# Second layer of a slot-gathered MLP with the activations as weights, third layer as three VectorE products

## What was changed

Layer 2 is turned round: the five hidden tiles (128 x 80) are the weights and W2 moves, 160 columns, so that the result lies with slots on partitions and has 160 hidden values and a constant 1 on the free axis. Rows of W3 are picked for each slot by one matmul from the gathered features (whose ninth entry is 1 for the pipeline that a slot uses) and copied by ScalarE. Each of the three results is one VectorE instruction: ReLU by `max`, product with the picked row, and sum. The gathered masks, the second ReLU on ScalarE, the third layer's matmuls, its bias and its turn go. The weights' one load becomes 21 loads, put after the other input loads, 14 of which turn columns of W3 and its biases into rows.

```diff
+            sp.dma_start(w2_of[:, :, 0:P], halves(F_MAIN, F_MAIN_REM)).then_inc(ld_ffn, 16)
+            sp.dma_start(w2_of[:, :, P:GE], halves(F_MAIN_REM, F_REM_MAIN)).then_inc(ld_ffn, 16)
+            sp.wait_ge(ffn_zeroed, 1)
+            sp.dma_start(w2_low[:, :, 0:P], halves(F_REM_MAIN, F_REM)).then_inc(ld_ffn, 16)
+            for k in range(4):
+                r = slice(BLK * k, BLK * (k + 1))
+                sp.dma_start(w2_low[r, k // 2, P:GE], ffn[r, F_REM + BLK * k:F_REM + BLK * (k + 1)]).then_inc(ld_ffn, 16)
+            for m in range(2):
+                row = slice(NFEAT * m + NFEAT - 1, NFEAT * (m + 1))
+                for o, q in ((0, 0), (1, 1), (2, 1)):
+                    main, low = F_W3 + BLK * q + 2 * o + m, F_W3 + 2 * BLK + 2 * o + m
+                    r = slice(BLK * (2 * q + m), BLK * (2 * q + m + 1))
+                    sp.dma_start(w3_rows[row, o, 0:P], ffn[:, main:main + 1].rearrange("p o -> o p"), allow_slow_non_contiguous=True
+                                 ).then_inc(ld_ffn, 16)
+                    sp.dma_start(w3_rows[row, o, P:GE], ffn[r, low:low + 1].rearrange("p o -> o p"), allow_slow_non_contiguous=True
+                                 ).then_inc(ld_ffn, 16)
+                sp.dma_start(w3_rows[row, :, GE:GE + 1], ffn[m:m + 5:2, F_B3:F_END].unsqueeze(0), allow_slow_non_contiguous=True).then_inc(ld_ffn, 16)
...
-            a.activation(hid1[:, 0:4, :], ps_hid, ACT.Relu).then_inc(relu1, 1)
-            act.wait_ge(l1_rem_ready, n)
-            a.activation(hid1[:, 4, :], ps_c[:, 0:SLOTS], ACT.Relu).then_inc(relu1_rem, 1)
+            a.activation(hid1[:, :, :], ps_hid, ACT.Relu).then_inc(relu1, 1)
+
+        def copy_w3(n):
+            act.wait_ge(w3_ready, n)
+            after(act, res_done, n - 1)
+            a.copy(w3_of[:, :, :], ps_c[0:SLOTS, 0:3 * RW].rearrange("p (o r) -> p o r", o=3)).then_inc(w3_copied, 1)
...
+                def dot(o, q):
+                    return v.scalar_tensor_tensor(terms[:, o, :], ps_h2[:, q, 0:GE + 1], 0.0, w3_of[:, o, 0:GE + 1], ALU.max, ALU.mult,
+                                                  accum_out=res[:, o:o + 1])
                 if k == 0:
+                    dve.wait_ge(l2_ready, n)
+                    dve.wait_ge(w3_copied, n)
+                    dot(0, 0)
+                    dot(1, 1)
                 elif k == 1:
+                    dot(2, 1).then_inc(res_done, 1)
...
+            def pick_w3(n):
+                t.matmul(ps_c[0:SLOTS, 0:3 * RW], featT[0:BLK, :].bitcast(F32), w3_rows[:, :, :].rearrange("p o r -> p (o r)"),
+                         start=True, stop=True).then_inc(w3_ready, 1)
...
             def layer2(n):
                 pe_.wait_ge(relu1, n)
                 for q in range(2):
+                    t.matmul(ps_h2[:, q, :], featT[:, :], b2_rows[:, :], start=True, stop=False)
                     for m in range(2):
+                        t.matmul(ps_h2[:, q, 0:GE], hid1[:, 2 * q + m, :], w2_of[:, m, :], start=False, stop=False)
+                    ins = t.matmul(ps_h2[:, q, 0:GE], hid1[:, 4, :], w2_low[:, q, :], start=False, stop=True)
                 ins.then_inc(l2_ready, 1)
...
                 if s == 1:
+                    pe_.wait_ge(b2_ready, 1)
+                    pe_.wait_ge(ld_ffn, 16 * 21)
...
                 elif s == G - 1:
                     gather(s, s)
                     layer1(s)
+                    pick_w3(s)
                     turn_selection(s, s)
                     layer2(s)
                     keep_busy(4)
-                    layer3(s)
-                    turn_result(s)
                     count(g)
```

More of the change, by code:

```diff
@@ L46 @@
 KF = 64
+GE = P + BLK
+RW = GE + 2
 MAGIC = 1.5 * 2.0 ** 23
-C_IDENT, C_NTRI, C_SLOT, C_NIBW, C_HOT, C_VAR, C_ROW, C_END = np.cumsum(
-    [0, P, P, SLOTS, FIELDS * NIB, NIB, 8, 1]).tolist()
+C_IDENT, C_NTRI, C_SLOT, C_NIBW, C_HOT, C_VAR, C_ROW, C_ONE, C_END = np.cumsum(
+    [0, P, P, SLOTS, FIELDS * NIB, NIB, 8, 1, 1]).tolist()
 F_MAIN, F_MAIN_REM, F_REM_MAIN, F_REM, F_W3, F_B3, F_END = np.cumsum([0, 2 * P, 2 * BLK, 2 * P, P, 3 * BLK, 1]).tolist()
@@ L76, in constants @@
     k[:, C_ROW] = i < batch
+    k[NFEAT - 1:PIPE_ROWS:NFEAT, C_ONE] = 1
     return k
@@ L137, in vit_layer @@
         var_pe = k_sb[:, C_VAR:C_ROW]
-        row_mask = k_sb[:, C_ROW:C_END]
+        row_mask = k_sb[:, C_ROW:C_ONE]
         ntri_bf = sb("ntri_bf", [P, P], BF16)
@@ L162, in vit_layer @@
         stateT_cls = sb("stateT_cls", [P, P])
[L163 to L169, removed]
+        w2_of = sb("w2_of", [P, 2, GE])
+        w2_low = sb("w2_low", [P, 2, GE])
+        b2_rows = sb("b2_rows", [KF, RW], F32R)
+        w3_rows = sb("w3_rows", [BLK, 3, RW])
         wf_sb = sb("wf_sb", [KF, 8, P])
@@ L207, in vit_layer @@
         featT = sb("featT", [KF, SLOTS], F32R)
-        slot_mask = sb("slot_mask", [SLOTS, 2])
         hid1 = sb("hid1", [P, 5, SLOTS])
-        hid2 = sb("hid2", [P, 3, SLOTS])
-        y3 = sb("y3", [3 * BLK, SLOTS])
-        y3m = sb("y3m", [SLOTS, 3, 3, 2])
+        w3_of = sb("w3_of", [SLOTS, 3, RW])
+        terms = sb("terms", [SLOTS, 3, GE + 1])
         res, res_up, res_int = sb("res", [SLOTS, 3]), sb("res_up", [SLOTS, 2]), sb("res_int", [SLOTS, 2])
@@ L218, in vit_layer @@
         ps_h = bank[3:5]
-        ps_hid = bank[5][:, 0:4 * SLOTS].rearrange("p (k n) -> p k n", k=4)
+        ps_hid = bank[5][:, 0:5 * SLOTS].rearrange("p (k n) -> p k n", k=5)
+        ps_h2 = bank[5][0:SLOTS, 0:2 * RW].rearrange("p (q r) -> p q r", q=2)
         ps_c = bank[6]
@@ L258, in vit_layer @@
             sem(n) for n in ("sel_ready", "gather_ready", "selT_ready", "gather_copied", "selT_copied"))
[L259 to L263, removed]
+        l1_ready, relu1, w3_ready, w3_copied, l2_ready = (
+            sem(n) for n in ("l1_ready", "relu1", "w3_ready", "w3_copied", "l2_ready"))
+        ffn_zeroed, b2_main, b2_ready = (sem(n) for n in ("ffn_zeroed", "b2_main", "b2_ready"))
+        res_done, res_rounded, res_back, delta_ready, spread_ready, o_done = (
+            sem(n) for n in ("res_done", "res_rounded", "res_back", "delta_ready", "spread_ready", "o_done"))
         o_stored, o_restored = sem("o_stored"), sem("o_restored")
@@ L315, in _ @@
             load_peT(3)
-            sp.dma_start(ffn_sb[:, :], ffn).then_inc(ld_ffn, 16)
             load_pe(2)
@@ L319, in _, with halves @@
             load_x(2, (2, G))
+            def halves(a, b):
+                return ffn[:, a:b].rearrange("p (m k) -> p m k", m=2)
+            sp.dma_start(w2_of[:, :, 0:P], halves(F_MAIN, F_MAIN_REM)).then_inc(ld_ffn, 16)
[15 more added lines that the diff above has]
+                sp.dma_start(w3_rows[row, :, GE:GE + 1], ffn[m:m + 5:2, F_B3:F_END].unsqueeze(0), allow_slow_non_contiguous=True).then_inc(ld_ffn, 16)
             for g in range(1, G):
@@ L357, in _ @@
             g_.tensor_scalar(BW2[:, :, NS:RG], BW[:, :, NS:RG], 2.0, None, ALU.mult).then_inc(w_doubled, 1)
+            g_.memset(w2_low[:, :, P:GE], 0.0)
+            g_.memset(w3_rows[:, :, :], 0.0).then_inc(ffn_zeroed, 1)
             g_.memset(feat_rows[:, :, :].bitcast(F32), 0.0).then_inc(rows_zeroed, 1)
@@ L378, in _ @@
             pool.wait_ge(wf_split, 1)
+            g_.tensor_copy(b2_rows[:, 0:P], w_feat[:, 5, :].bitcast(F32))
+            g_.memset(b2_rows[:, GE + 1:RW].bitcast(F32), 0.0)
+            g_.tensor_copy(b2_rows[:, GE:GE + 1], k_sb[0:KF, C_ONE:C_END])
+            g_.tensor_tensor(b2_rows[:, P:GE], w_feat[:, 7, 0:BLK].bitcast(F32), w_feat[:, 7, BLK:2 * BLK].bitcast(F32), ALU.add
+                             ).then_inc(b2_ready, 1)
             for g in range(1, G + 1):
@@ L454, in copy_gather @@
                 act.wait_ge(gather_ready, n)
-                a.copy(featT[:, :], ps_c[0:KF, P:P + SLOTS])
                 if tiles(g) > TPG:
@@ L458, in copy_gather @@
                     a.copy(selT[:, TPG, :], ps_c[0:SLOTS, 3 * P:4 * P])
-                after(act, y3_masked, n - 1)
-                a.copy(slot_mask[:, :], ps_c[0:SLOTS, 2 * P:2 * P + 2]).then_inc(gather_copied, 1)
+                a.copy(featT[:, :], ps_c[0:KF, P:P + SLOTS]).then_inc(gather_copied, 1)
             def hidden1(n):
                 act.wait_ge(l1_ready, n)
-                a.activation(hid1[:, 0:4, :], ps_hid, ACT.Relu).then_inc(relu1, 1)
-                act.wait_ge(l1_rem_ready, n)
-                a.activation(hid1[:, 4, :], ps_c[:, 0:SLOTS], ACT.Relu).then_inc(relu1_rem, 1)
+                a.activation(hid1[:, :, :], ps_hid, ACT.Relu).then_inc(relu1, 1)
[3 more added lines that the diff above has]
+                a.copy(w3_of[:, :, :], ps_c[0:SLOTS, 0:3 * RW].rearrange("p (o r) -> p o r", o=3)).then_inc(w3_copied, 1)
             def copy_selT(n):
@@ L471, in copy_selT @@
                 a.copy(selT[:, 0:TPG, :], ps_sel[0:SLOTS, :].rearrange("p (c t) -> p c t", t=P)).then_inc(selT_copied, 1)
[L473 to L483, removed]
             copy_pe(0)
@@ L525, in _ @@
                     copy_selT(s)
```

(39 more changed lines are left out.)

## What the kernel has to compute

```python
h = x @ W + pe                        # (16, 1024, 512), then a class token is put in front
h = h + attn(layernorm(h))            # decayed cumulative sum over tokens, 128 states
h = h + ffn(layernorm(h))

# ffn: most tokens pass through; a marked token runs one of two small pipelines on 2 positions
def _pipeline(h, W, b):               # GE_DIM = 160, only 4 entries of the input are not zero
    for i in range(3):
        h = einsum('bspd,od->bspo', h, W[i]) + b[i]
        if i < 2: h = relu(h)
    return h
y = where(m_add, _pipeline(x_ge, Wa, ba), where(m_sub, _pipeline(x_ge, Ws, bs), x_ge))
res_lo, res_hi = clip(round(y[..., 0, 100])), clip(round(y[..., 1, 100]))
carry = round(y[..., 1, 101]) > 0.5
out[..., 128:144] += 2 * onehot(res_lo) * active     # 144:160 for res_hi, 160 for carry
```

## The kernel as it stood

| | |
|---|---|
| time, median of 3 runs | 98.38 us (98.1 to 98.98) |
| profiled execution, its own time | 99.11 us |
| its span on the slowest core (core 0) | 97.2 us |
| spans of the 8 cores | 90.1 to 97.2 us |
| PE / PEld / DVE / ACT / POOL busy | 77.6 / 59.4 / 60.6 / 43.6 / 25.4 us |
| share of the chain that ended last | PE 45%, DVE 17%, DMA 13%, SyncE's queue 10%, issue 9%, ACT 4% |
| DVE L697, 128x128 f32 with PSUM input, mean of one | 343 ns |

### Profiler output for the unedited kernel

The page is one execution under the profiler, slowest core; times in us unless marked ns, Lnnn a source line. Parts: engine busy times, 40 slices in busy tenths (PEclk is TensorE's granted clock), DMA queues, the critical chain, the costliest instruction groups (busy, mean ns, idle before and its releaser), DMA issues.

```text
span 97.2 us, 1557 instructions; the slowest of 8 cores (90.1 to 97.2 us)
## 1 busy us (share of the span) xinstructions
PE 77.6 (80%) x458; PEld 59.4 (61%) x458; DVE 60.6 (62%) x290; ACT 43.6 (45%) x107; POOL 25.4 (26%) x54
## 2 busy tenths in 40 slices
PE   5999059912999993999999999998989969896200
PEld 5899059902997632974777666884558647783100
DVE  0796814789006899899998879989953855000400
ACT  5124921100131363569693495934995196402000
POOL 5160000056007390056943143031700500000000
PEclk9999966997558999999999999999999999855555
DMA  2999899999998200000000001900065004980020
GB/s 40 261 154 149 168 270 315 323 290 209 301 383 193 65 0 0 0 0 0 0 7 0 3 3 58 375 0 3 0 238 195 5 3 179 342 288 0 3 66 9
DMA packets 8321, 11.90 MB, mean 122 GB/s; under 512 B 2994, under 2 KB 4274, under 8 KB 8308
## 3 DMA queue, kind: packets, MB, share of 16 engines
q1 hardware_dynamic: 8308, 11.76, 42.1%
HBM read 7.56 MB, written 4.20 MB: 121 GB/s over the span
## 4 chain that ended last, share of the span: by engine, by line
PE 45%; DVE 17%; DMA 13%; SPq 10%; issue 9%; ACT 4%; DVEq 1%; ACTq 0%
DMA peT<-in_peT 13%; PE bank L1062 9%; PE bank L1030 5%; PE bank L1119 4%; DVE h L727 4%; PE bank L1072 4%; PE bank L1061 3%; SPq L307 3%; PE bank L1044 3%; PE bank L1108 2%; DVE state_in L697 2%; PE bank L1122 2%; ACT o_sb L441 2%; DVE rs L674 2%; PE bank L1117 2%
## 5 line engine op out<-in xcount | busy, mean ns | idle before, releaser
L1062 PE MATMUL bank<-wc_sb,stateT 128*128 128x512 f32 x32 | 16.3, 592 | 0.0
L1030 PE MATMUL bank<-BW,peT 128*128 128x160 f32 x64 | 12.9, 368 | 4.1 <-DMA peT<-in_peT 4.1
L441 ACT ACTIVATE o_sb<-h,h_sum 128x512 f32<-128x512 f32 x17 | 12.2, 717 | 5.1 <-DVE h L727 4.9
L1030 PEld LDWEIGHTS bank<-BW,peT 128*128 128x128 f32 x64 | 11.9, 244 | 4.1 <-issue 4.1
L449 ACT ACTIVATE o_sb<-h,out_bias,out_scale 128x512 f32<-128x512 f32 x17 | 12.4, 805 | 0.8 <-POOL out_bias L386 0.8
L727 DVE SCALAR_TENSOR_TENSOR h<-bank,pe_sb 128x512 f32<-128x512 f32 x16 | 11.0, 686 | 1.4 <-PE bank L1062 1.3
L1044 PE MATMUL bank<-pe_u,k_sb 128*128 128x160 f32 x32 | 7.7, 345 | 3.5 <-DMA k_sb<-in_consts 3.4
L1061 PE MATMUL bank<-w_x,xT 128*128 128x512 f32 x16 | 9.3, 578 | 0.0
L1044 PEld LDWEIGHTS bank<-pe_u,k_sb 128*128 128x128 f32 x32 | 5.8, 218 | 5.0 <-DMA k_sb<-in_consts 3.7
L364 POOL TENSOR_SCALAR xT<-xr 128x512 fp32r<-128x512 f32 x3 | 4.5, 1491 | 15.5 <-DMA xr<-in_x_rep 15.5
L404 POOL TENSOR_SCALAR sel<-k_sb,slot_of 128x80 fp32r<-128x80 f32 x13 | 6.2, 497 | 6.9 <-DVE slot_of L805 6.9
(11 more groups left out here) (153 smaller groups left out, 164.9 us busy)
## 6 DMA issues: line engine op xcount, KB each, us to landing
out<-o_sb SPq DMA_DIRECT2D x3, 1024.0 KB
peT<-in_peT SPq DMA_DIRECT2D x4, 512.0 KB, 11.2
pe_sb<-in_pe SPq DMA_DIRECT2D x4, 512.0 KB, 14.1
out<-o_sb SPq DMA_DIRECT2D x1, 640.0 KB
xr<-in_x_rep SPq DMA_DIRECT2D x2, 256.0 KB, 9.1
wc_sb<-in_wc SPq DMA_DIRECT2D x1, 512.0 KB, 9.7
xr<-in_x_rep SPq DMA_DIRECT2D x1, 512.0 KB, 15.9
ffn_sb<-in_ffn SPq DMA_DIRECT2D x1, 400.5 KB, 13.0
```

What stands on the lines that cost most here:

```text
L441: a.activation(o_sb[:, i, :], h1[:, i, :], ACT.Square, bias=h_sum[:, i:i + 1], scale=-float(D), accum_out=h_sq[:, i:i + 1]).then_inc(h_squ ...
L1030: ins = t.matmul(ps_pe(k), peT[:, k, c, :], BW2[:, c, :], start=(c == 0), stop=(c == DC - 1))
L1062: t.matmul(ps_h[i % 2][:, :], stateT[:, g % 2, c * P:(c + 1) * P], CT, start=False, stop=True).then_inc(h_ready, 1)
```

## Measured

The kernel now needs 4.0% less time.

The changed kernel takes 94.59 us (median of 4 runs; before 98.68 in the same comparison). The ratio to before is 0.9598, 95% interval 0.9523 to 0.9673: faster by 3.3 to 4.8%, or 3.2 to 4.7 us. One of the four runs of each kernel (103.56 us after, 104.96 before) fell in a slower state, in which some cores are granted less of the clock, and the ratio is taken from the other three. The forecast was 95.7 us, with 93.8 to 98.9 as its range.

A forecast was written before the change was run, and what follows sets the result against it. The prediction took the MLP to stand alone on the path in step 4 and nearly so in step 3. Gains of 1.9 and 0.8 us, 2.7 in all, took 98.38 to about 95.7 us, range 93.8 to 98.9.

The forecast's parts named there:

- steps 1 and 2: First two small-MLP passes: TensorE saves 0.7 us each, fuller VectorE pays 0.7 each, so nothing was counted.
- Step 4: Last small-MLP pass, where the MLP stands alone on the path: claimed to give back about 1.9 us.
- The stretch behind layer 2: Step 4, second ReLU to sum: 2.22 us claimed to become three VectorE products, about 1.1 us.
- The pick of W3, less the mask gather: Step 4: pick costs 0.86 us, some 0.45 hidden behind the first ReLU; dropping the mask gather saves 0.3.
- Step 3: Third small-MLP pass, where VectorE waits for the turned result: claimed to give back 0.8 us.
- The way to the other side: 21 loads issued last delay the first gather; landing at 52 us, time ends near 100; slower by over 1%: 0.15.

## Looking back

### Why the prediction was right, and which terms were mis-sized

A step is counted here from one gather of the small MLP to the next, and step 4 from its gather to the addition of its result, by the median of the eight cores.

**The main cause.** The kernel is 4% faster because the small MLP's result reaches VectorE straight from layer 2, in the two last steps, where no other work covers the way. Before, the result went from TensorE to ScalarE (ReLU), back (third layer), to ScalarE (bias), back (turn) and then to VectorE. With those hand-offs put back into the passes of steps 3 and 4, as work whose result nothing uses, step 3 went from 9.61 to 10.90 us (10.92 before the change) and step 4 from 6.75 to 8.27 (8.57 before): 2.8 us, against the 3.1 that the change saves there. The shorter layer 2, 3.07 to 2.47 us, is the smaller part: made longer by two products of no use, 0.54 to 0.70 us of matmul, it added 0.70 us to step 4 and 0.26 to step 3. Together they come to more than 3.1; on the other side stand the pick of W3 and VectorE's longer products, which the change pays for.

**Where it acts.** The forecast had the gain in steps 3 and 4 and none in steps 1 and 2, since VectorE, 10.39 of 11 us busy, would pay for its longer products what TensorE saves. That held. The steps changed by -0.01, +0.18, -1.31 and -1.82 us. With the new MLP in steps 3 and 4 alone those two took 9.75 and 6.75 us, the whole gain; with it in steps 1 and 2 alone the four steps added up to 42.99 us against 42.89 before, and the time could not be told from before (ratio 0.9907, 0.9802 to 1.0011).

**Step 4, 1.9 us forecast, 1.82 measured.** That the sum came out is partly luck, since its terms were off both ways. Layer 2 was forecast to save 1.0 us and saved 0.60, 3.07 to 2.47. Both sides of that difference were half-clock prices: the 4.84 us of before came from the one core whose clock had fallen there, and the 0.58 us for a product of 160 columns from rows that the forecast took to have a mean granted clock of 0.70, while over those rows themselves (23.78 to 28.38 us) it was 0.50. Near half clock the price was good: on three cores of the kernel with the new MLP in steps 3 and 4 alone, whose granted clock over layer 2 of step 3 was 0.58, the new layer 2 took 4.05 us, where 3.9 was forecast. The stretch behind layer 2 was forecast to go from 2.22 to 1.1 us, and went on core 1 from 2.25 to 0.88, because three products of 161 elements follow each other every 0.25 us, 0.83 in all, where 1.1 was counted. The pick of W3, less the mask gather, was to cost 0.1 and cost 0.27 on core 1.

**Step 3, 0.8 us forecast, 1.31 measured.** This is the term that was mis-sized. What was counted, VectorE's wait for the turned result less its longer products, was right: 1.12 us of wait went, and from the reduction ahead of the result to rounding it was 0.77 us less on core 1. Left out was that ScalarE's squares, with two small operations less among them, and TensorE's next gather, with no turn ahead of the matmuls before it, also come sooner: the reduction starts 0.26 us earlier after the gather, and the next gather 0.27 us earlier after the rounding.

**The way to the other side,** the 21 late loads holding the first gather, hardly came about. With one load in their place the steps were the same to 0.01 us and the first gather started no sooner (45.1 us in the median of the cores, 44.6 with 21). Element-wise issues that were feared at 1 us took 0.5 to 0.8 on core 1; the dear ones were the first two, at 5.96 and 5.68 us, which the forecast had not priced. The margin was not wide: the last issue ended between 1.6 and 4.7 us ahead of a core's first gather, and on the core with 1.6 a late load may have cost about 0.4 us.

**What stays open.** The steps account for 2.96 us and the measured gain is 3.2 to 4.7. The time is that of the slowest core, and in the profile of before that core ran layer 2 of step 4 at half clock, which cost it 1.7 us more than the others. Between the two profiled executions, 99.11 and 94.41 us, this closes the sum: on their slowest cores step 4 is 3.53 us shorter and step 3 1.31, steps 1 and 2 are 0.22 longer, and the first gather starts 0.09 sooner. The forecast had no such term: its 2.7 us is near the 2.96 of the steps, and the rest of its distance to 94.59 us lies here as far as is known. Over step 4 the granted clock was below 0.9 on every core before and 1.00 on every core after. Filling TensorE's waits in step 4 of the kernel before kept its clock full and step 4 at 8.57 us on every core, but its time, 99.28 us beside 100.4, did not separate. With the old hand-offs put back, no core's clock was below 0.92 in step 4, the steps added up to 42.74 us, nearly the 42.89 of before, and the time was 97.35 us. So part of the gain beyond 2.96 us may be that the slowest core loses its clock less often; this was not shown.

### What to carry to other kernels

Here a chain of small layers was worth shortening by its number of turns between engines where it stood alone, 3.1 us in two steps, and worth nothing in the two steps where the engine that took over the work was already full: read gather to gather, step by step, before pricing anything. Putting the activations as weights lets the next layer's sum run along the free axis of one VectorE instruction, which took four hand-offs away here. When all cores run the same program, compare steps by the median of the cores; the slowest one alone mixes in its clock. Before a row is used as a price, read the granted clock over that row itself and not over a stretch around it.

### What the runs showed of the hardware

Turning layer 2 round doubled the columns of each product and lengthened it by a sixth. In the chain of step 4 on core 1, four instructions of 80 columns with 128-column weights took 0.60 us before (80.37 to 80.97), and four of 160 columns with 80-column weights 0.70 after (83.21 to 83.91). That the weight load sets the pace in the first form fits another row of before, step 1 of core 0, where eight instructions of the same 80 columns with 32-column weights took 0.28 us in all; no run changes the weights alone, so it is not shown. Instructions of one line on core 1 (min/median/max ns), the first line of before and the others of after in a fence of their own:

```profile
L1119 PEld LDWEIGHTS bank<-hid,ffn_sb x32: 186/190/192, 46.5 to 81.7; 128*128 128x128 f32 x32
```

```profile
L1133 PEld LDWEIGHTS bank<-w_of,hid x32: 146/150/150, 51.1 to 84.7; 128*80 128x80 f32 x32
L1124 PEld LDWEIGHTS bank<-w_rows,featT x8: 141/142/144, 49.9 to 82.0; 32*80 32x80 f32 x8
```

A load of 80 columns takes 150 ns with 128 rows and 142 with 32, and one of 128 columns 190: the columns count and the rows hardly do. The Trainium skill, "TensorE: Matmul & The Clock Gate", section "LDWEIGHTS (loading the stationary operand)", says the same, that the time follows the columns and not the contraction; this case's trace agrees.

Where TensorE had short waits for ScalarE in step 4, the granted clock fell to half within that step on all eight cores in the profiled execution of before, on one of them early in layer 2, which took 4.77 us there and 3.07 to 3.21 on the others; with those waits filled, layer 2 took 3.06 to 3.08 on all eight. In the kernel with the new MLP in steps 3 and 4 alone, three cores had layer 2 of step 3 at 4.05 us in place of 2.46, with a granted clock of 0.58 over it, which cost 1.2 us of their step. In the kernel with it in steps 1 and 2 alone, one core took 14.66 us for step 3 in place of 10.88, with a granted clock of 0.57 from 74 to 86 us. Each of these is one execution.
